# Attention over a paged cache: where in a step GpSimd issues its gathers

### What is the reference?

```python
q = _rmsnorm(einsum('bsd,ed->bse', x, Wq).reshape(b, s, 32, 128), q_norm_w)
k = _rmsnorm(einsum('bsd,ed->bse', x, Wk).reshape(b, s, 8, 128), k_norm_w)
v = einsum('bsd,ed->bse', x, Wv).reshape(b, s, 8, 128)
q, k = _rope(q, pos), _rope(k, pos)
kc = k_cache[block_table].reshape(b, 512, 8, 128)      # the gathers
vc = v_cache[block_table].reshape(b, 512, 8, 128)
k_all, v_all = concatenate([kc, k], axis=1), concatenate([vc, v], axis=1)
...
probs = softmax(where(valid, einsum('bqhd,bkhd->bhqk', q, k_all) * SCALE, -1e30))
o = einsum('bhqk,bkhd->bqhd', probs, v_all)
return einsum('bse,de->bsd', o.reshape(b, s, 4096), Wo)
```

### What was edited?

All four gathers of a step, with the addition that computes their row numbers and the waits ahead of them, are issued at the end of GpSimd's body. Before, two of them (and the addition) stood between the split of the values and the norm of the keys, and two at the end. Waits, data and destinations are the same.

```diff
                     pool.tensor_tensor(v_lo[i.parity][:, :, :], kv[i.parity][:, :, P:2 * P], v_hi[i.parity][:, :, :].bitcast(F32),
                                        ALU.subtract).then_inc(v_lo_done, 1)
-                if more:
-                    if cur:
-                        pool.wait_ge(v_lo_done, i.times(1, 1))
-                        pool.wait_ge(kc_turned, i.times(1, 1))
-                        pool.wait_ge(k_roped, i.times(1, 1))
-                        gather(m, range(KT - 2))
                 if nxt:
                     pool.wait_ge(k_squared, n.times(1, 1))
...
                     pool.tensor_tensor(r_q[n.parity][:, :], rms_q[:, :], minus_half[:, :], ALU.pow).then_inc(q_rms, 1)
                 if more:
-                    gather(m, range(KT - 2, KT) if cur else range(KT))
+                    if cur:
+                        pool.wait_ge(v_lo_done, i.times(1, 1))
+                        pool.wait_ge(kc_turned, i.times(1, 1))
+                        pool.wait_ge(k_roped, i.times(1, 1))
+                    gather(m, range(KT))
```

### What did one profiled run look like?

How to read it: one execution, slowest core, us unless ns; L and a number is a source line. 1 busy time by engine, 2 the same in 40 slices (tenths; PEclk the granted TensorE clock), 3 DMA queues, 4 the chain that set the end, 5 groups by cost and what they waited for, 6 DMA issues and landing times. The chain is left out here.

```text
span 1304.2 us, 27912 instructions
## 1 busy us (share of the span) xinstructions
PE 1248.9 (96%) x7280; PEld 1076.7 (83%) x7280; DVE 938.8 (72%) x2086; ACT 846.0 (65%) x2123; POOL 858.0 (66%) x982
## 2 busy tenths in 40 slices
PE   5994899999999999999999999999999999999969
PEld 3783688888888888888888888888888888888747
DVE  6464677777777777777777777777777777777654
ACT  4223677777777777776777777777777776777510
POOL 3505777777777777777777777777777777777130
PEclk9996899999999999999999999999999999999989
DMA  8245333333333333333333333333333333332051
GB/s 291 77 128 179 105 104 119 116 117 121 121 111 117 108 102 114 117 117 121 115 116 110 102 109 117 116 121 121 117 114 114 103 102 116 117 121 77 1 133 65
DMA packets 77267, 149.60 MB, mean 115 GB/s; under 512 B 10816, under 2 KB 31680, under 8 KB 76992
## 3 DMA queue, kind: packets, MB, share of 16 engines
q1 hardware_dynamic: 64960, 115.80, 26.7%
q0 software_dynamic: 12288, 33.57, 8.1%
HBM read 138.32 MB, written 11.01 MB: 115 GB/s over the span
## 5 line engine op out<-in xcount | busy, mean ns | idle before, releaser
L802 POOL DMA_INDIRECT kv<-in_kv,rows x256 | 266.0, 1039 | 106.5 <-POOL rows L797 52.9
L987 DVE CUSTOM_DVE_ANT_0 prob<-ps,mask,r_q 128x640 f32<-128x640 f32 x256 | 225.2, 880 | 90.9 <-PE ps L289 90.7
L894 ACT ACTIVATE prob<-prob,least 128x640 f32<-128x640 f32 x256 | 210.9, 824 | 103.3 <-DVE least L987 103.1
L890 ACT ACTIVATE pt_hi<-ps 128x512 fp32r<-128x512 f32 x320 | 191.6, 599 | 121.7 <-PE ps L1094 121.7
L976 DVE TENSOR_TENSOR pt_lo<-ps,pt_hi 128x512 fp32r<-128x512 f32 x320 | 220.0, 688 | 61.7 <-ACT pt_hi L890 57.6
L1094 PE MATMUL ps<-cst,prob 128*128 128x128 f32 x1280 | 192.3, 273 | 2.0 <-DVE prob L1003 1.9
L287 PE MATMUL ps<-w_hi,xs 128*128 (+1 forms) x512 | 179.9, 351 | 13.6 <-DVE w_lo L968 11.9
L1094 PEld LDWEIGHTS ps<-cst,prob 128*128 128x128 f32 x1280 | 158.1, 141 | 37.5 <-DVE prob L1003 1.2
L287 PE MATMUL ps<-kt_hi,qt_hi 128*128 128x320 f32 x512 | 179.9, 351 | 1.3 <-DVE kt_lo L1053 0.8
L289 PE MATMUL ps<-w_hi,xs 128*128 (+1 forms) x512 | 174.5, 341 | 0.0
L288 PE MATMUL ps<-w_lo,xs 128*128 (+1 forms) x512 | 174.0, 340 | 0.0
(11 more groups left out here) (239 smaller groups left out, 2836.6 us busy)
## 6 DMA issues: line engine op xcount, KB each, us to landing
xs<-x_split SPq DMA_DIRECT2D x64, 512.0 KB, 3.3
mask<-mask_tab SPq DMA_DIRECT2D x64, 320.0 KB, 3.9
w_raw<-in_att_w SPq DMA_DIRECT2D x63, 320.0 KB, 2.8
rope<-rope_tab SPq DMA_DIRECT2D x64, 256.0 KB, 3.7
kv<-in_kv,rows POOLq DMA_INDIRECT x256, 3.0
prob<-in_att_w SPq DMA_DIRECT2D x1, 2560.0 KB, 12.6
mask_tab<-mask_part SPq DMA_DIRECT2D x8, 320.0 KB, 2.2
x<-in_x SPq DMA_DIRECT2D x2, 1024.0 KB, 8.3
```

What stands on the lines that cost most here:

```text
L802: pool.indirect_dma_start(kv[p][:, j, :], None, t["kv"], bass.IndirectOffsetOnAxis(ap=rows[p][:, j:j + 1], axis=0)).then_inc(kv_in[p], 16)
L890: act.activation(out, ps[:, bank, 0:width], ACT.Copy).then_inc(hi_done, 1)
L894: act.activation(prob[:, i.parity, h, :], prob[:, i.parity, h, :], ACT.Exp, bias=least[:, h:h + 1], scale=-1.0, accum_out=den[:, h:h + 1]) ...
L987: dve.tensor_tensor_reduce(prob[:, p, h, :].rearrange("p (a k) -> p a k", a=2), ps[:, BANK_S + 2 * (h % 2):BANK_S + 2 * (h % 2) + 2, 0:KEY ...
```

### How long did it take before?

| | before |
|---|---|
| time, median of 3 runs | 1308.08 us (1307.64 to 1308.58) |
| time of the profiled execution | 1306.22 us |
| its span | 1304.2 us |
| granted TensorE clock, mean | 0.985 |
| busy: TensorE (PE) | 1248.9 us, 96% |
| busy: VectorE (DVE) | 938.8 us, 72% |
| busy: GpSimd (POOL) | 858.0 us, 66% |
| busy: ScalarE (ACT) | 846.0 us, 65% |

### What was predicted before the run?

The prediction took TensorE to bound the attention loop; with no work removed, nothing late and no wait gone, its terms summed to 0 us, giving 1308.3 us, between 1305.5 and 1316.

### Faster or slower?

New time over old: 0.9967, so close to no change.

The changed kernel takes 1302.7 us (median of 14 runs, 1295.24 to 1305.17) against 1307.4 us for the kernel before (1305.6 to 1308.91). The ratio is 0.9967 with a 95% interval of 0.9953 to 0.9981: 4.7 us faster by the medians, 2.5 to 6.1 us by the interval. The two profiled executions differ less: 1302.92 against 1306.22 us, spans of 1300.8 against 1304.2 us, which is 3.3 to 3.4 us.

The account below looks back on a forecast made before the run.

Parts of the forecast that it names:

- TensorE bounds the loop and a step lasts 17.3 us: Attention loop: TensorE busy for 96% of the span, a step about 17.3 us, GpSimd busy for only 66%.
- what opens the next step on GpSimd starts 3.7 us later: GpSimd's step: two gathers, the row-number addition and the pause move to its end, so the next step opens 3.7 us later.
- 1.3 us of slack remain for the queries: Queries' rotation ends near 726.2, TensorE turns them at 727.49; 1.3 us of the present 5.0 us of slack remain.
- the gathers land in time and the norms stay where they are: Last gather lands by 725.0, TensorE reads at 727.92; values' split ends near 727.8, norms stay about where they are.
- The strongest way to a slower time: Gathers and values' split slow beside VectorE; some 60 steps lose about 0.2 us each, about 1320 us; slower by over 0.2%: 0.23.
- nothing that TensorE waits for today goes away, so that the sum is 0 us: Attention loop: nothing reaches TensorE late and none of its present waits goes away, so the change sums to 0 us.

### Why was the prediction wrong?

The prediction was 1308.3 us, no change, with a range of 1305.5 to 1316 us. Measured were 1302.7 against 1307.4 us, a ratio of 0.9967 (0.9953 to 0.9981), faster and below the range.

The main cause, shown by experiment: in step 0, the first step of the attention loop, the pipeline fills. There two gathers and the addition of their row numbers took 3.45 us of GpSimd in front of the norm of the keys, and TensorE waited 4.48 us for the rotated keys with no other work. Behind the change it waits 1.15 us, and the 3.33 us last to the end. With step 0 alone put back to the old order, and the loop left in the new one, the kernel took 1307.49 us against 1306.68 us of the kernel before, a ratio of 1.0000 (0.9986 to 1.0013). With two gathers of step 0 left out, the other two behind the norms and the loop in the old order, it took 1303.45 against 1306.72 us, 0.9973 (0.9956 to 0.9990). With all four gathers of step 0 in front of the norm, TensorE waited 6.52 us there, and the kernel took 1308.37 against 1306.68 us, 1.0028 (1.0006 to 1.0049). The traces agree: from the first pages that TensorE turns in step 0 to those of the last step they take 1076.37 us in the kernel before, 1073.28 in the changed one, 1076.80 with step 0 alone put back and 1074.10 with the two gathers left out.

The clock is not the cause. Its mean was 0.62 between 138 and 142 us in both traces, and over step 0 TensorE was busy for 16.51 us before and 16.49 after: the two differ in idle time alone.

Point by point:

- That TensorE bounds the loop and a step lasts 17.3 us: held. From the second step's pages to the last step's the two traces take 1054.25 and 1054.49 us.
- That what opens the next step on GpSimd starts 3.7 us later: held in kind, 3.3 us measured. The split of weights starts at 717.94 us, and 3.24 us are to be added to compare with 717.87 before, since TensorE is that much ahead.
- That 1.3 us of slack remain for the queries: 2.0 us did, 0.4 of the 0.7 us from the smaller shift. The queries are done at 722.28 and turned at 724.25.
- That the gathers land in time and the norms stay where they are: held. The last gather before that step's turn of pages is issued at 716.99 and lands at most 4.1 us later, by 721.1; TensorE reads pages at 724.68. The norm of the keys waits 0.80 us for ScalarE.
- The strongest way to a slower time, gathers and the split of values slowed beside VectorE's normalisations: did not happen. The split of values took 1.58 us there and 1.57 before, the four gathers behind it 0.94 to 1.11 us each. Its price, about 1320 us, also lay above the stated range.
- That nothing that TensorE waits for today goes away, so that the sum is 0 us: this step failed. It was read from one steady step and used for all. In that steady step the norm of the keys still waited 0.25 us for ScalarE behind the gathers, and the keys were rotated by 729.80, 0.86 us before TensorE turned them, as TensorE had other matmuls to run. In step 0 the norm waited for the gathers alone, and TensorE for the keys. The missed term is 3.3 us, once. The rows of the steady step, in the kernel before:

```profile
727.85 0.19 POOL L855 TENSOR_SCALAR rms_k<-ssq_k 128x1 f32<-128x1 f32 x1 [0.25 <-ACT sq L941]
...
729.52 0.28 DVE L1049 SCALAR_TENSOR_TENSOR k_a<-k_b,rms_k,k_a 128x64 f32<-128x64 f32 x1
...
730.66 0.27 PE L1211 MATMUL ps<-cst,k_a 128*128 128x128 f32 x1
```

The wait of the norm for ScalarE stands in only 28 of the 58 steps between 200 and 1200 us of the kernel before. What makes the gathers harmless in the steady loop is that TensorE has work until the keys are there: it waited for them in 2 of these 58 steps.

The old profile had the sign of it. The line of TensorE's busy tenths in the kernel before, 40 slices of 32.6 us, has an 8 (80 to 90% busy) in its fifth place, 130 to 163 us, where the loop begins and 9s follow:

```profile
PE   5994899999999999999999999999999999999969
```

After the change it is a 9:

```profile
PE   5994999999999999999999999999999999999969
```

A second lesson came from a run that put only step 0 into the new order and left the loop in the old: it took 1305.71 against 1306.68 us, a ratio of 0.9997 (0.9987 to 1.0007). Step 0 gained, and step 1 lost 2.2 us of it, as six gathers then stood between two norms of keys in place of four. The part of the change that acts in the loop brings no time, but it keeps what step 0 gained. A run with the new order up to step 2 and the old one from step 3 gave back 3.54 us in step 3, and took 1306.13 against 1306.72 us, a ratio of 0.9992 (0.9974 to 1.0010).

Of that 3.54 us TensorE's wait for the rotated keys was 1.85 us. For the rest TensorE was busy longer: 18.95 us in that step, against 17.25 in the step from 157.60 to 174.85 us of the kernel before. In the 4 us behind the wait the granted clock was 0.57, so that by the two levels (1.0 and 0.5) 3.4 us of the 4 ran at 1.2 GHz (0.43 / 0.5 x 4). The Trainium skill, in "TensorE: Matmul & The Clock Gate" under "Terms", puts the penalty of such time at about its length times the share of pulses withheld. With one half of 3.4 us that is an estimate of 1.7 us, and with the wait 3.6 us. The trace agrees, with 3.54. That it agrees so closely may be in part chance: in the step that lost 2.2 us the clock was 1.00 throughout and TensorE idled 1.69 us, and 0.5 us of longer busy time are left there that no clock explains.

What stays open: the medians differed by 4.7 us the first time and by 2.8 us when the changed kernel was timed again, 1303.92 against 1306.72 us, with a ratio of 0.9988 (0.9973 to 1.0003). The wait in step 0 explains 3.3 us. Step 0 was 4.2 us shorter than before in an execution of the changed kernel whose clock stayed high there; 0.9 us of that are a difference between executions and not the change. Whether the clock in the first steps makes all the rest of the difference between timings was not tested by itself.

### What carries over to other kernels?

A change to a software pipeline is costed in three places: the steady step, the steps that fill the pipeline and those that drain it. An engine with time to spare in the steady step can be last in the fill, where the busiest engine lacks the work that otherwise hides the wait. And work moved later in one step only is a debt: look at the next place where that engine has to be on time, and move it there too.

### What did the runs show of the hardware?

The lower clock in step 0 cost about 1.2 us, in the kernel before and in the changed one alike. That is an estimate from TensorE's busy time in that step: 16.51 and 16.49 us, and 15.33 us when the changed kernel was timed again and the clock was 1.00 all through the step. Between 138 and 142 us the mean granted clock was 0.62 in the kernel before and in the changed one, with 2.35 and 2.36 us of work of TensorE in the 4 us ahead. Before, TensorE did nothing in those 4 us and the clock was 0.52 in the next 4, most of them at 1.2 GHz; after the change it worked 2.97 us and the clock was 0.95 in the next 4. When the changed kernel was timed again, the clock stayed at 1.00 from 134 to 146 us, though TensorE worked only 1.53 us between 134 and 138: the same program gets its slow stretches in different places. Windows of the kernel before (start and end, length, the busy time of TensorE, its weight loads, VectorE, ScalarE and GpSimd, each with its count of instructions, then the granted clock, the busy share of the DMA engines and their GB/s):

```profile
138.00:142.00 4.00, 0.00 (x0) 0.00 (x0) 0.87 (x3) 1.53 (x9) 3.37 (x7) 0.62 0.21 68
142.00:146.00 4.00, 3.66 (x13) 3.25 (x14) 3.02 (x7) 1.50 (x3) 3.50 (x4) 0.52 0.55 188
```

And of the changed kernel:

```profile
138.00:142.00 4.00, 2.97 (x11) 2.67 (x12) 3.49 (x8) 2.93 (x12) 1.61 (x4) 0.62 0.44 144
142.00:146.00 4.00, 4.00 (x20) 3.26 (x20) 1.61 (x4) 1.52 (x3) 2.90 (x3) 0.95 0.65 199
```

The mean time of a gather on GpSimd fell from 1039 to 992 ns with the place where it stands, 11.9 us over 256 gathers. GpSimd's busy time fell from 858.0 to 839.9 us, and nothing came of that: with the loop in the new order and step 0 in the old one the ratio was 1.0000. What makes a gather longer stays open.

The two longer steps of each trace stand 28 steps apart, in the kernel before and in the changed one. In the kernel before GpSimd sat idle for 2.21 us ahead of a gather in one of them, where 0.30 us is the rule. What it waited for stays open.
